# Window-attention transformer stage: block-band copies moved from ScalarE to DMAs, and five steps reordered

## The chip, the cores and the metric

The kernel runs on one core of one Trainium2 chip. Its engines work side by side, each through its own instructions in a fixed order, and meet only at semaphores: TensorE (PE, its weight loads PEld), VectorE (DVE), ScalarE (ACT), GpSimd (POOL) and SyncE (SP, which here only issues DMAs). The metric is the device time of one execution in microseconds (us), lower is better.

## The reference

The input is 4 sequences of 1024 tokens of width 128. Four blocks follow one another, each wrapped as `x = x + layernorm(block(layernorm(x)))`: a 7-wide local attention, a mixture of experts, a full attention with a Fourier bias, and a 6-layer transformer with window attention. Only the last one is touched by the change. Each of its layers computes, with 16 heads of 64, windows of 32 tokens and an inner width of 341:

```python
for i in range(DEPTH):                       # 6 layers
    x = attn_layer(shift_tokens(x), ...) + x
    x = ffn_layer(shift_tokens(x), ...) + x

def attn_layer(x, Wqkv, qs, ksc, Wo):
    q, k, v = split(x @ Wqkv)
    q = l2norm(q) * qs; k = l2norm(k) * ksc
    q = q * cos * scale + rotate_half(q) * sin * scale
    k = k * cos * inv   + rotate_half(k) * sin * inv
    # each window of 32 queries sees its own 32 keys and the 32 before them
    attn = softmax(where(mask, -max, q @ k.T * 8.0))
    return (attn @ v) @ Wo

def ffn_layer(x, g, bln, W1, b1, W2, b2):
    xn = (x - mean) / sqrt(var + 1e-05) * g + bln
    a, gate = split(xn @ W1 + b1)
    return a * gelu(gate) @ W2 + b2
```

`shift_tokens` moves the second half of the features by one token.

## The kernel before

`local_transformer_stage` works through the 4096 tokens in 32 tiles of 128, for 6 layers: 192 tiles. It is a software pipeline written out by hand. `run` calls one function `slot(n, u, k, live)` per engine and step n; an engine's instructions stand in the order of its slot function. A slot starts tile n and carries on older tiles: `a` is true where tile n exists, `s` for tile n-1, `f` for n-2, `g` for n-3. Slots come in pairs, u = 0 (here: the even slot) and u = 1 (the odd slot), since the feed-forward part works on two tiles at once, with its steps spread over `odd`, `even` and `late`. The loops in the middle of the stage have one pair as their body.

The path of a tile, by the names of tiles and by the lines of this kernel:

- TensorE multiplies `xin` by `wqkv` for q and k (L1150) into the PSUM banks `ring`; ScalarE copies them out to `qk_raw` (L1313), squares them (L1320).
- VectorE multiplies `qk_raw` by the cosine table into `qk_part` (L1454, q and k apart), GpSimd multiplies the swapped halves by the sine table into `qk_swap` (L1602, four instructions); VectorE adds both (L1477). VectorE sums the squares (L1468, L1472), GpSimd takes the power -0.5 (`rnorm`, L1609), VectorE scales `qk_part` with it in the next slot (L1504), which lets TensorE transpose it (L1165) and ScalarE copy out `qt` and `kt` (L1330).
- TensorE makes the scores `sp` (L1180, L1187). VectorE finds the maximum (L1484) and subtracts it (L1486, `probs`). ScalarE takes the exponential (L1341). VectorE sums (L1493) and inverts (L1497), GpSimd multiplies (L1592, `probs_n`).
- VectorE transposes the probabilities in 32x32 blocks (L1462 `own_t` for the window's own keys, L1463 `prev_t` for the keys before). The blocks go to the tile `band`: own_t's diagonal by four ScalarE copies (L1377), prev_t's by four DMAs from SyncE (L1079). TensorE multiplies `v` by the band (L1204, L1208), in two runs of instructions called `attended`.
- TensorE makes v (L1171); ScalarE loads the next `xin` (L1346) and copies v out (L1353). The last 32 rows of v go to `v_prev` by a DMA of SyncE (L1082), which the next v copy waits for (`v_carried`), since it overwrites what the DMA reads.
- Feed-forward, for two tiles: Wo (L1238), residual (L1545), centring (L1250), variance (L1261), `var_eps` (L1555), GpSimd's power and a diagonal matrix with it (L1584, L1586), its broadcast by TensorE (L1245), `xn` (L1537, L1540), W1 (L1271), gelu with its table load (L1397, L1401), `hid` (L1512), W2 (L1225), residual (L1523).

SyncE's slot waits for `blocks_ready` (after L1463), issues its band DMAs, waits for `pv_ready` (after L1208), and issues the v_prev DMA. `blocks` on VectorE waits, before it overwrites `own_t` and `prev_t`, until the copies and DMAs of the slot before are done.

## Time and profile before

| what | value |
|---|---|
| times of 3 runs | 7104.39, 7113.98, 7116.89 us |
| median | 7113.98 us |
| the profiled execution | 7104.39 us, its span 7102.6 us |
| PE busy | 5396.8 us (76%) |
| DVE busy | 4579.1 us (64%) |
| ACT busy | 3469.8 us (49%) |
| POOL busy | 3105.5 us (44%) |
| mean granted TensorE clock | 0.887 of full speed |

The shares are means over all four stages. GpSimd is nearly idle up to 3000 us; the transformer stage runs from there to about 7000 us, and there the shares differ: they are read from stretches of that stage alone. A timeline of one pair of slots shows the order of the work; it repeats with little change over the stage. An engine's idle time matters only where another engine then waits for it.

### The profile page before, as it was taken

The page shows a single profiled execution, that of the slowest core. Times are in us where ns is not written, and L with a number is a line of the kernel's source. Part 1 is how long each engine was busy: PE and PEld are TensorE (multiplying, and loading weights), DVE is VectorE, ACT ScalarE, POOL GpSimd, SP SyncE. Part 2 cuts the span into 40 slices and gives each one's busy share as a digit, 9 for nine tenths or more (in the row PEclk, how much of TensorE's full clock was granted, in tenths as well). Part 3 has the DMA queues.
Part 4 walks back from the last instruction along what each step waited for, and adds up shares of the span by engine and source line. Part 5 has one row for each costly group of instructions (what it writes and reads, how often), then busy time and mean ns, then how long its engine had stood idle before and what let it go on. Part 6 is the DMA issues. An engine that isn't in the chain of part 4 may idle for free. (4 is left out here: it accounts for less than half of the span.)

```text
span 7102.6 us, 149155 instructions
## 1 busy us (share of the span) xinstructions
PE 5396.8 (76%) x55030; PEld 3291.0 (46%) x55030; DVE 4579.1 (64%) x5698; ACT 3469.8 (49%) x5663; POOL 3105.5 (44%) x1391
## 2 busy tenths in 40 slices
PE   4736777187584848678888888888888888888886
PEld 3524444022121212245556555656565665656554
DVE  4352111342332414489998888888888888889995
ACT  0002222023131312266777677677776776777773
POOL 0000000000000000187777777777777777777773
PEclk8658888588696968899999999999999999999997
DMA  0000000300101010010001000100100010001001
GB/s 17 0 7 20 27 27 27 50 3 11 17 0 27 0 27 1 35 32 20 19 20 41 19 18 23 38 19 20 40 20 18 20 40 20 18 20 25 18 20 35
DMA packets 116571, 152.29 MB, mean 21 GB/s; under 512 B 28616, under 2 KB 67410, under 8 KB 114750
## 3 DMA queue, kind: packets, MB, share of 16 engines
q1 hardware_dynamic: 116448, 150.66, 9.4%
q8 instruction: 76, 1.25, 0.1%
q14 instruction: 47, 0.39, 0.0%
HBM read 63.67 MB, written 11.53 MB: 11 GB/s over the span
## 5 line engine op out<-in xcount | busy, mean ns | idle before, releaser
L1602 POOL TENSOR_TENSOR d_qk_swap<-d_qk_raw,d_rot 128x512 f32<-128x512 f32 x768 | 1329.0, 1761 | 13.5 <-ACT d_qk_raw L1313 13.4
L99 POOL TENSOR_TENSOR ln_post_rstd<-ln_post_var,neg_half 128x8 f32<-128x8 f32 x16 | 27.4, 1712 | 2918.2 <-DVE ln_post_var L80 2918.2
L1609 POOL TENSOR_TENSOR d_rnorm<-d_sq_clip,neg_half 128x32 f32<-128x32 f32 x192 | 1048.1, 5459 | 87.9 <-DVE d_sq_clip L1472 87.1
L866 DVE TENSOR_REDUCE c_mx<-c_ps 128x1 f32<-128x512 f32 (+3 forms) x768 | 417.3, 556 | 772.5 <-PE c_ps L737 768.6
L1454 DVE TENSOR_TENSOR d_qk_part<-d_qk_raw,d_rot 128x1024 f32<-128x1024 f32 x384 | 878.0, 2306 | 38.8 <-ACT d_qk_raw L1313 32.5
L834 ACT ACTIVATE c_pt<-c_ps 128x512 f32<-128x512 f32 (+1 forms) x640 | 354.5, 555 | 1116.6 <-PE c_ps L752 1114.7
L1592 POOL TENSOR_TENSOR d_probs_n<-d_probs,d_prec 128x1024 f32<-128x1024 f32 x192 | 545.0, 2839 | 626.3 <-DVE d_prec L1497 626.2
L1150 PE MATMUL d_ring<-d_wqkv,d_xin 128*128 (+1 forms) x1536 | 724.1, 612 | 71.4 <-ACT d_xin L1346 54.1
L1377 ACT ACTIVATE d_band<-d_own_t 32x512 f32<-32x512 f32 x768 | 482.2, 628 | 458.4 <-DVEq L1464 451.7
L766 PE MATMUL c_ps<-c_pt,c_vg 128*32 128x512 f32 (+3 forms) x1536 | 629.6, 507 | 4.7 <-DVE c_ots L871 4.7
L1238 PE MATMUL d_ff<-d_ot,d_wo 128*128 128x256 f32 x1536 | 389.2, 411 | 139.3 <-DVE x_all L1523 139.3
L1165 PE MATMUL d_ring<-ident,d_qk_part 128*128 128x128 f32 x3072 | 436.8, 300 | 57.7 <-DVE d_qk_part L1504 53.1
L1165 PEld LDWEIGHTS d_ring<-ident,d_qk_part 128*128 128x128 f32 x3072 | 389.2, 156 | 169.4 <-issue 116.5
L1468 DVE TENSOR_REDUCE d_sq_sum<-d_qk_sq 128x32 f32<-128x2048 f32 x192 | 438.9, 2286 | 38.8 <-issue 37.5
L1313 ACT ACTIVATE d_qk_raw<-d_ring 128x512 f32<-128x512 f32 x768 | 423.1, 590 | 78.0 <-PE d_ring L1150 74.4
L1150 PEld LDWEIGHTS d_ring<-d_wqkv,d_xin 128*128 128x128 f32 x1536 | 270.8, 191 | 403.5 <-issue 318.1
L1504 DVE TENSOR_TENSOR d_qk_part<-d_qk_part,d_rnorm 128x2048 f32<-128x2048 f32 x192 | 434.1, 2261 | 10.5 <-POOL d_rnorm L1609 10.5
L1477 DVE TENSOR_TENSOR d_qk_part<-d_qk_part,d_qk_swap 128x2048 f32<-128x2048 f32 x192 | 438.4, 2283 | 0.0
L1320 ACT ACTIVATE d_qk_sq<-d_qk_raw 128x1024 f32<-128x1024 f32 x384 | 408.1, 1063 | 3.1
L1238 PEld LDWEIGHTS d_ff<-d_ot,d_wo 128*128 128x128 f32 x1536 | 308.7, 206 | 205.3 <-issue 160.5
L557 DVE TENSOR_TENSOR b_part<-b_py,b_b 128x512 f32<-128x512 f32 x64 | 44.3, 692 | 529.3 <-PE b_py L452 529.3
L1171 PE MATMUL d_ring<-d_wqkv,d_xin 128*128 (+1 forms) x768 | 382.0, 620 | 0.9
(259 smaller groups left out, 9952.1 us busy)
## 6 DMA issues: line engine op xcount, KB each, us to landing
d_band<-d_prev_t SPq DMA_DIRECT2D x576, 64.0 KB, 2.0
d_v_prev<-d_v SPq DMA_DIRECT2D x191, 128.0 KB, 2.3
b_w<-in_L_ffn_w SPq DMA_DIRECT2D x64, 256.0 KB, 3.4
d_band_prev<-d_prev_t SPq DMA_DIRECT2D x192, 64.0 KB, 1.9
d_wqkv<-in_L_ffn_Wqkv SPq DMA_DIRECT2D x6, 1536.0 KB, 9.0
c_kp<-c_k_scratch SPq DMA_DIRECT2D x30, 256.0 KB
c_qp<-c_q_scratch SPq DMA_DIRECT2D x24, 256.0 KB
d_rot<-in_rot_base SPq DMA_DIRECT2D x6, 1024.0 KB, 8.0
```

What stands on the lines that cost most here:

```text
L766: mm = eng.matmul(ps[32 * hh:32 * hh + 32, OB, q0:q0 + nq], vg[:, kt, hh, :], pt[j % 4][:, col:col + nq], start=(opens and k == 0), stop=T ...
L1150: eng.matmul(ring[c % 3][:, :], xin[p][:, :], wqkv[:, bass.ds(par, 1), c * 512:(c + 1) * 512].rearrange("p l n -> p (l n)"), start=True, s ...
L1165: mm = eng.transpose(ring[(c + 1) % 3][:, j * P:(j + 1) * P], qk_part[1 - p][:, which, h:h + 2, :].rearrange("p h d -> p (h d)"), ident[:, :])
L1238: mm = eng.matmul(ff[:, 0, :], wo[:, c, :], ot[:, c, :, :].rearrange("p u t -> p (u t)"), start=(c == 0), stop=(c == 7))
L1377: eng.activation(band[p][r, w, :, :], own_t[r, :, :], ACT.Copy)
L1454: return eng.tensor_tensor(qk_part[p][:, which], qk_raw[:, which], rot[:, bass.ds(par, 1), which, 0, bass.ds(i, 1), :].rearrange("p l t d ...
L1468: eng.tensor_reduce(sq_sum[:], qk_sq[:].rearrange("p a h d -> p (a h) d"), AX.X, ALU.add)
L1477: eng.tensor_tensor(flat, flat, qk_swap[:].rearrange("p a h d -> p (a h d)"), ALU.add)
L1504: eng.tensor_tensor(heads, heads, rnorm[:, :].unsqueeze(2).broadcast_to((P, 2 * HEADS, DH)), ALU.mult).then_inc(rope_ready, 1)
L1592: eng.tensor_tensor(probs_n[:], probs[:], prec[:, :].unsqueeze(2).broadcast_to((P, HEADS, 2 * WIN)), ALU.mult).then_inc(pn_ready, 1)
L1602: mm = eng.tensor_tensor(qk_swap[:, which, :, out:out + hd], qk_raw[:, which, :, src:src + hd], rot[:, bass.ds(par, 1), which, 1, bass.ds( ...
L1609: eng.tensor_tensor(rnorm[:, :], sq_clip[:, :], neg_half[:, 0:2 * HEADS], ALU.pow).then_inc(rn_ready, 1)
```

## The change

Six places of `local_transformer_stage` change.

1. The four ScalarE copies of `own_t` into `band` are gone, with the semaphore `own_ready`. SyncE issues four more DMAs in their place, each ahead of the corresponding one of `prev_t`, so eight stand ahead of the v_prev DMA. TensorE's `attended` and VectorE's `blocks` wait for 128 instead of 64 counts of `band_ready` per slot.
2. ScalarE takes the exponential of an even slot's scores at the end of that slot, after the gelu, instead of in the next slot after the first two copies of `qk_raw`.
3. TensorE's broadcast of the reciprocal deviation stands ahead of `attended` in the even slot instead of behind it.
4. VectorE's `hid` (odd slot) stands ahead of the scaling by `rnorm` instead of behind it.
5. VectorE's `xn` (even slot) stands ahead of the sum of squares instead of behind it.
6. GpSimd's power and diagonal (even slot) stand behind `probs_n` instead of ahead of it.

```diff
@@ -986,7 +986,6 @@
         ss_ready, rn_ready, swap_ready, rope_ready = sem("ss_ready"), sem("rn_ready"), sem("swap_ready"), sem("rope_ready")
         s_ready, sub_ready, exp_ready, blocks_ready = sem("s_ready"), sem("sub_ready"), sem("exp_ready"), sem("blocks_ready")
         v_carried, pv_ready, ot_ready, added = sem("v_carried"), sem("pv_ready"), sem("ot_ready"), sem("added")
-        own_ready = sem("own_ready")
         rec_ready, pn_ready, band_ready = sem("rec_ready"), sem("pn_ready"), sem("band_ready")
         wo_ready, x1_ready, c_ready, csq_ready, cx_ready, var_done = (
             sem(s) for s in ("wo_ready", "x1_ready", "c_ready", "csq_ready", "cx_ready", "var_done"))
@@ -1075,6 +1074,7 @@
                             eng.wait_ge(pv_ready, n - 3)
                         for w in range(4):
                             r = slice(32 * w, 32 * w + 32)
+                            eng.dma_start(band[u][r, w, :, :], own_t[r, :, :]).then_inc(band_ready, 16)
                             to = band[u][32 * w - 32:32 * w, w, :, :] if w else band_prev[u][96:128, :, :]
                             eng.dma_start(to, prev_t[r, :, :]).then_inc(band_ready, 16)
                     if g:
@@ -1191,8 +1191,7 @@
 
                     def attended():
 
-                        eng.wait_ge(band_ready, 64 * (n - 2))
-                        eng.wait_ge(own_ready, n - 2)
+                        eng.wait_ge(band_ready, 128 * (n - 2))
                         eng.wait_ge(ot_ready, n - 3)
                         eng.wait_ge(v_carried, 16 * (n - 3))
 
@@ -1229,6 +1228,9 @@
                         turn(1)
                         turn(2)
                         turn(3)
+                    if even:
+                        eng.wait_ge(diag_ready, k - 2)
+                        eng.matmul(ff[:, 0, :], ones[:, :], rstd_diag[:].rearrange("p u t -> p (u t)"), start=True, stop=True).then_inc(bc_ready, 1)
                     if odd:
                         eng.wait_ge(wo_in, (layer(n - 5) + 1) * 16)
                         eng.wait_ge(ot_ready, n - 3)
@@ -1240,9 +1242,6 @@
                         mm.then_inc(wo_ready, 1)
                     if u == 0 and g:
                         attended()
-                    if even:
-                        eng.wait_ge(diag_ready, k - 2)
-                        eng.matmul(ff[:, 0, :], ones[:, :], rstd_diag[:].rearrange("p u t -> p (u t)"), start=True, stop=True).then_inc(bc_ready, 1)
                     if s:
                         scores()
                     if odd:
@@ -1335,9 +1334,8 @@
                             eng.wait_ge(wo_ready, k - 1)
                         eng.activation(ot[:, :, 1 - p, :], op[:], ACT.Copy).then_inc(ot_ready, 1)
 
-                    def exponent(m):
-
-                        eng.wait_ge(sub_ready, m + 1)
+                    def exponent():
+                        eng.wait_ge(sub_ready, n)
                         eng.activation(probs[:], probs[:], ACT.Exp, scale=8.0).then_inc(exp_ready, 1)
 
                     def values():
@@ -1355,9 +1353,6 @@
                     if a:
                         raw(0)
                         raw(1)
-                    if f and u == 1:
-                        exponent(n - 2)
-                    if a:
                         square(0)
                         raw(2)
                         raw(3)
@@ -1368,14 +1363,6 @@
                         turned(3)
                     if a:
                         square(1)
-                    if f:
-                        eng.wait_ge(blocks_ready, n - 1)
-                        if live(4):
-                            eng.wait_ge(pv_ready, n - 3)
-                        for w in range(4):
-                            r = slice(32 * w, 32 * w + 32)
-                            eng.activation(band[p][r, w, :, :], own_t[r, :, :], ACT.Copy)
-                        eng.drain().then_inc(own_ready, 1)
                     if g and u == 0:
                         attended()
                     if s:
@@ -1386,7 +1373,7 @@
                         eng.activation(cx_sq[:, :], ff[:, 1, :], ACT.Square).then_inc(csq_ready, 1)
                         eng.activation(cx[:, :], ff[:, 1, :], ACT.Copy).then_inc(cx_ready, 1)
                     if s and u == 1:
-                        exponent(n - 1)
+                        exponent()
                     if g and u == 1:
                         attended()
                     if s:
@@ -1400,6 +1387,8 @@
                             eng.wait_ge(w1_ready, 3 * (k - 3) + c + 1)
                             eng.activation(gate[0:w, c, :], ff_bank(c)[0:w, 0:FB], ACT.Gelu,
                                            bias=b1[0:w, bass.ds(par_f, 1), 3 + c:4 + c].rearrange("p l c -> p (l c)")).then_inc(gelu_ready, 1)
+                    if s and u == 0:
+                        exponent()
 
                 run(eng, slot, layer_start)
 
@@ -1457,8 +1446,7 @@
                     def blocks():
                         eng.wait_ge(pn_ready, n - 1)
                         if g:
-                            eng.wait_ge(band_ready, 64 * (n - 2))
-                            eng.wait_ge(own_ready, n - 2)
+                            eng.wait_ge(band_ready, 128 * (n - 2))
                         eng.transpose(own_t[:], probs_n[:, :, WIN:2 * WIN])
                         eng.transpose(prev_t[:], probs_n[:, :, 0:WIN])
                         eng.drain().then_inc(blocks_ready, 1)
@@ -1498,11 +1486,6 @@
 
                     if f and u == 0:
                         total()
-                    if s:
-                        eng.wait_ge(rn_ready, n)
-                        heads = qk_part[1 - p][:].rearrange("p a h d -> p (a h) d")
-                        eng.tensor_tensor(heads, heads, rnorm[:, :].unsqueeze(2).broadcast_to((P, 2 * HEADS, DH)),
-                                          ALU.mult).then_inc(rope_ready, 1)
                     if late:
                         par_f = eng.snap(parity(n - 7))
                         for c, (lo, w) in enumerate(FFC):
@@ -1512,6 +1495,11 @@
                             eng.scalar_tensor_tensor(out=hid[0:w, c, :], in0=ff_bank(c)[0:w, FB:2 * FB],
                                                      scalar=b1[0:w, bass.ds(par_f, 1), c:c + 1].rearrange("p l c -> p (l c)"), in1=gate[0:w, c, :],
                                                      op0=ALU.add, op1=ALU.mult).then_inc(hid_ready, 1)
+                    if s:
+                        eng.wait_ge(rn_ready, n)
+                        heads = qk_part[1 - p][:].rearrange("p a h d -> p (a h) d")
+                        eng.tensor_tensor(heads, heads, rnorm[:, :].unsqueeze(2).broadcast_to((P, 2 * HEADS, DH)),
+                                          ALU.mult).then_inc(rope_ready, 1)
                     if f and u == 1:
                         total()
                     if a:
@@ -1528,8 +1516,6 @@
                         cosine(1).then_inc(cos_done, 1)
                     if f:
                         blocks()
-                    if a:
-                        squares()
                     if even:
                         par_f = eng.snap(parity(n - 6))
                         eng.wait_ge(bc_ready, k - 2)
@@ -1538,6 +1524,8 @@
                         eng.drain()
                         gb = ln_gb[:, bass.ds(par_f, 1), :].rearrange("p l c -> p (l c)")
                         eng.tensor_scalar(xn[:, :], xn[:, :], gb[:, 0:1], gb[:, 1:2], ALU.mult, ALU.add).then_inc(xn_ready, 1)
+                    if a:
+                        squares()
                     if odd:
                         at = eng.snap(column(n - 5))
                         eng.wait_ge(wo_ready, k - 1)
@@ -1579,18 +1567,18 @@
                 def slot(n, u, k, live):
                     a, s, f = live(0), live(1), live(2)
                     even = u == 0 and live(6)
+                    if f:
+                        eng.wait_ge(rec_ready, n - 1)
+                        if live(3):
+                            eng.wait_ge(blocks_ready, n - 2)
+                        eng.tensor_tensor(probs_n[:], probs[:], prec[:, :].unsqueeze(2).broadcast_to((P, HEADS, 2 * WIN)),
+                                          ALU.mult).then_inc(pn_ready, 1)
                     if even:
                         eng.wait_ge(ve_ready, k - 2)
                         eng.tensor_tensor(rstd[:, :], var_eps[:, :], neg_half[:, 0:2], ALU.pow)
                         eng.drain()
                         eng.tensor_tensor(rstd_diag[:], ident[:, :].unsqueeze(1).broadcast_to((P, 2, P)), rstd[:, :].unsqueeze(2).broadcast_to((P, 2, P)),
                                           ALU.mult).then_inc(diag_ready, 1)
-                    if f:
-                        eng.wait_ge(rec_ready, n - 1)
-                        if live(3):
-                            eng.wait_ge(blocks_ready, n - 2)
-                        eng.tensor_tensor(probs_n[:], probs[:], prec[:, :].unsqueeze(2).broadcast_to((P, HEADS, 2 * WIN)),
-                                          ALU.mult).then_inc(pn_ready, 1)
                     if a:
                         par, i = eng.snap(parity(n)), eng.snap(n % TB)
                         if s:
```

SyncE, one even slot in the loop of the middle layers, before. The tile names are those of the list above, and `waits` names semaphores:

```order
L1075 REGISTER_ALU [waits d_blocks_ready]
L1079 DMA d_band_prev<-d_prev_t 32x512 [waits d_pv_ready]
L1079 DMA d_band<-d_prev_t 32x512 x3
L1081 REGISTER_ALU
L1082 DMA d_v_prev<-d_v 32x1024 [waits d_pv_ready]
```

and now:

```order
L1074 REGISTER_ALU [waits d_blocks_ready]
L1077 DMA d_band<-d_own_t 32x512 [waits d_pv_ready]
L1079 DMA d_band_prev<-d_prev_t 32x512
L1077 DMA d_band<-d_own_t 32x512
L1079 DMA d_band<-d_prev_t 32x512
L1077 DMA d_band<-d_own_t 32x512
L1079 DMA d_band<-d_prev_t 32x512
L1077 DMA d_band<-d_own_t 32x512
L1079 DMA d_band<-d_prev_t 32x512
L1081 REGISTER_ALU
L1082 DMA d_v_prev<-d_v 32x1024 [waits d_pv_ready]
```

Four DMAs from `own_t` have come between `blocks_ready` and the v_prev DMA, which keeps its place at the end of the slot.

TensorE, an even slot from the last of the transposes of q and k to the mask's product, before. Semaphores that begin with a_ or c_ are numbers freed by earlier stages and used again here:

```order
L1165 MATMUL d_ring<-ident,d_qk_part 128x128 [waits c_o_turned]
L1165 MATMUL d_ring<-ident,d_qk_part 128x128 x3
L1194 ISA
L1196 REGISTER_ALU [waits d_own_ready,d_band_ready]
L1197 REGISTER_ALU [waits d_ot_ready]
L1204 MATMUL d_op<-d_band,d_v 64x128 [waits d_v_carried]
L1204 MATMUL d_op<-d_band,d_v 64x128 x15
L1208 MATMUL d_op<-d_band_prev,d_v_prev 64x32 x16
L1244 ISA
L1245 MATMUL d_ff<-d_rstd_diag,d_ones 128x256 [waits d_diag_ready]
L1180 ISA [waits a_prod_used,d_sub_ready,c_o_turned]
L1180 MATMUL d_sp<-d_mask,d_ident_b 128x512 x2
```

and now:

```order
L1165 MATMUL d_ring<-ident,d_qk_part 128x128 [waits c_o_turned]
L1165 MATMUL d_ring<-ident,d_qk_part 128x128 x3
L1232 ISA
L1233 MATMUL d_ff<-d_rstd_diag,d_ones 128x256 [waits d_diag_ready]
L1194 ISA
L1195 REGISTER_ALU [waits d_band_ready]
L1196 REGISTER_ALU [waits d_ot_ready]
L1203 MATMUL d_op<-d_band,d_v 64x128 [waits d_v_carried]
L1203 MATMUL d_op<-d_band,d_v 64x128 x15
L1207 MATMUL d_op<-d_band_prev,d_v_prev 64x32 x16
L1180 ISA [waits a_prod_used,d_sub_ready,c_o_turned]
L1180 MATMUL d_sp<-d_mask,d_ident_b 128x512 x2
```

The broadcast L1245 (now L1233), which waits for GpSimd's diagonal, has moved from behind the 32 products of `attended` to ahead of them.

GpSimd, the start of an even slot, before:

```order
L1584 TENSOR_TENSOR d_rstd<-d_var_eps,neg_half 128x2 [waits d_ve_ready]
L1586 TENSOR_TENSOR d_rstd_diag<-ident,d_rstd 128x256
L1589 ISA
L1591 REGISTER_ALU [waits d_rec_ready]
L1592 TENSOR_TENSOR d_probs_n<-d_probs,d_prec 128x1024 [waits d_blocks_ready]
L1600 ISA [waits d_added]
```

and now:

```order
L1573 REGISTER_ALU [waits d_rec_ready]
L1574 TENSOR_TENSOR d_probs_n<-d_probs,d_prec 128x1024 [waits d_blocks_ready]
L1577 ISA
L1578 TENSOR_TENSOR d_rstd<-d_var_eps,neg_half 128x2 [waits d_ve_ready]
L1580 TENSOR_TENSOR d_rstd_diag<-ident,d_rstd 128x256
L1588 ISA [waits d_added]
```

The power and the diagonal stood ahead of the wait for `rec_ready` and of `probs_n`; they now stand between `probs_n` and the first of the four sine multiplies (L1602, now L1590).

## Rows read from the trace of the kernel before

The row of busy times gives the stretch and its length, then the busy us (x instructions) of PE, PEld, DVE, ACT and POOL, the granted TensorE clock, the DMA share and GB/s. In a timeline row the columns are the start in us, the length in us, engine, line, operation, output and inputs, count, and in brackets the idle time before it with what ended it.

**Rows 1.** Busy time by engine in one stretch.

```profile
5500.00:6000.00 500.00, 432.72 (x5834) 299.17 (x5833) 444.49 (x413) 354.99 (x577) 380.44 (x170) 0.96 0.11 27
```

**Rows 2.** The waits of 3100 to 7000 us: total, times, longest.

```profile
DVE d_var_eps L1555 <- PE d_ff L1261: 137.0, 94, 4.4
...
PE d_op L1271 <- DVE d_xn L1540: 63.5, 73, 0.9
...
ACT d_v L1353 <- DMA d_v_prev<-d_v: 47.9, 88, 1.7
```

**Rows 3.** Timeline of one pair, 5900 to 5942 us (start, length): SyncE and v_prev.

```profile
5918.28 0.66 DVE L1463 STREAM_TRANSPOSE d_prev_t<-d_probs_n 128x512 f32<-128x512 f32 x1
5919.08 2.54 ACT L1377 ACTIVATE d_band<-d_own_t 32x512 f32<-32x512 f32 x4 [2.58 <-DVEq L1464]
5919.14 0.51 SPq L1079 DMA_DIRECT2D d_band_prev<-d_prev_t  x1
5919.70 1.86 SPq L1079 DMA_DIRECT2D d_band<-d_prev_t  x3
5921.68 0.51 SPq L1082 DMA_DIRECT2D d_v_prev<-d_v  x1
5923.26 0.29 ACT L1346 ACTIVATE d_xin<-x_all 128x128 f32 x1
5924.08 1.08 ACT L1353 ACTIVATE d_v<-d_ring 128x512 f32<-128x512 f32 x2 [0.53 <-DMA d_v_prev<-d_v]
```

**Rows 4.** The same timeline: from the gelu to the softmax sum.

```profile
5925.18 1.28 ACT L1397 ACT_TABLE_LOAD   x1
5926.58 0.82 ACT L1401 ACTIVATE d_gate<-d_op,d_b 128x256 f32<-128x256 f32 x2
5927.30 0.46 ACT L1401 ACTIVATE d_gate<-d_ff,d_b 85x256 f32<-85x256 f32 x1
5927.83 2.28 DVE L1504 TENSOR_TENSOR d_qk_part<-d_qk_part,d_rnorm 128x2048 f32<-128x2048 f32 x1
5930.03 0.87 DVE L1512 SCALAR_TENSOR_TENSOR d_hid<-d_op,d_b,d_gate 128x256 f32<-128x256 f32 x2
5930.04 1.06 ACT L1341 ACTIVATE d_probs<-d_probs 128x1024 f32<-128x1024 f32 x1
5930.81 0.47 DVE L1512 SCALAR_TENSOR_TENSOR d_hid<-d_ff,d_b,d_gate 85x256 f32<-85x256 f32 x1
5931.21 1.20 DVE L1493 TENSOR_REDUCE d_psum_row<-d_probs 128x16 f32<-128x1024 f32 x1
```

**Rows 5.** The same timeline: GpSimd beside VectorE's two-input multiplies.

```profile
5908.57 0.70 POOL L1584 TENSOR_TENSOR d_rstd<-d_var_eps,neg_half 128x2 f32<-128x2 f32 x1 [2.16 <-DVE d_var_eps L1555]
5909.41 0.61 POOL L1586 TENSOR_TENSOR d_rstd_diag<-ident,d_rstd 128x256 f32<-128x256 f32 x1
5910.69 3.75 POOL L1592 TENSOR_TENSOR d_probs_n<-d_probs,d_prec 128x1024 f32<-128x1024 f32 x1 [0.66 <-DVE d_prec L1497]
5912.59 5.14 DVE L1454 TENSOR_TENSOR d_qk_part<-d_qk_raw,d_rot 128x1024 f32<-128x1024 f32 x2
5914.39 6.95 POOL L1602 TENSOR_TENSOR d_qk_swap<-d_qk_raw,d_rot 128x512 f32<-128x512 f32 x4
5921.76 5.43 POOL L1609 TENSOR_TENSOR d_rnorm<-d_sq_clip,neg_half 128x32 f32<-128x32 f32 x1 [0.42 <-DVE d_sq_clip L1472]
5922.92 2.29 DVE L1477 TENSOR_TENSOR d_qk_part<-d_qk_part,d_qk_swap 128x2048 f32<-128x2048 f32 x1
5936.73 1.27 DVE L1454 TENSOR_TENSOR d_qk_part<-d_qk_raw,d_rot 128x1024 f32<-128x1024 f32 x1
```

**Rows 6.** The same timeline: TensorE in the even slot.

```profile
5912.81 2.00 PE L1165 MATMUL d_ring<-ident,d_qk_part 128*128 128x128 f32 x16 [0.23 <-DVE d_qk_part L1504]
5917.68 0.70 PE L1245 MATMUL d_ff<-d_rstd_diag,d_ones 128*128 128x256 f32 x2
5920.24 1.98 PE L1171 MATMUL d_ring<-d_wqkv,d_xin 128*128 x4
```


## The prediction

> **What bounds the kernel now.** I read the busy times of a stretch first. In the transformer stage VectorE is busy 444 of 500 us (89%), TensorE 433, GpSimd 380, ScalarE 355 [rows 1]. VectorE is the engine to look at, and 11% of its time is open. The list of waits says what for: of some 41.5 us per pair of slots (3900 us hold 94 pairs, by the count of `var_eps`) only 137.0 / 94 = 1.46 us is a long wait, for TensorE's variance in the odd slot [rows 2]; the rest is small gaps. So a pair lasts as long as VectorE's list of work plus its waits. Anything that becomes ready later than VectorE reaches it adds to every pair, and anything that shortens VectorE's own instructions is gained 94 times.
>
> Then I read one pair in the timeline; below, times are us after 5900. Two things there matter. First, a row of the v copies says that ScalarE already waits 0.53 us for the v_prev DMA [rows 3], and it did so in 88 pairs, 47.9 us in all [rows 2]: this DMA is just in time. Second, VectorE's two-input multiplies and GpSimd's do not run side by side. The two cosine products take 5.14 us from 12.59, though one alone takes 1.27, and GpSimd's `probs_n` before them stretches over 3.75 us from 10.69 [rows 5]. One waits out the other: `probs_n` ends at 14.44, the first cosine product then runs for about 1.1 (till 15.5), the first sine product goes between, and the second cosine product ends at 17.73.
>
> **The change part by part.** *The copies.* Four ScalarE copies of 2.54 us per slot go [rows 3]. They stand where ScalarE has time: after them it waits for TensorE's scores and v, so I count nothing for them. In their place SyncE issues four DMAs ahead of v_prev. In the even slot VectorE's transposes end at 18.94, the first DMA starts at 19.14, v_prev's at 21.68: four issues cost 2.54, that is 0.63 each, of which 0.51 is the issue itself. v is copied out 2.40 us after v_prev's issue (24.08) [rows 3]. With eight issues ahead v_prev starts 5.08 us after the first one and the v copy begins 0.20 + 5.08 + 2.40 = 7.68 us after the transposes end: 26.62, if these stay at 18.94. In the odd slot v_prev waits for `attended`, which comes later than eight issues take, so nothing is added there. `blocks` and `attended` of the next slot come over 10 us after the last DMA is issued, so the doubled count of `band_ready` costs them nothing.
>
> *GpSimd's power and diagonal behind `probs_n`, TensorE's broadcast first.* The pair took 0.84 + 0.61 = 1.45 us from 8.57, in idle time [rows 5]. Now it begins at 14.44, where the first cosine product takes its turn. The power then runs from 15.5 to 16.2. A power instruction does not shut VectorE out for its whole length: the addition L1477 begins 1.16 us into the 5.43 us of `rnorm` and still takes 2.29 [rows 5], as the same size does elsewhere. So the second cosine product follows at 15.45 with no sine product in between and ends at 16.72, 1.0 us earlier than 17.73. The diagonal (0.61) comes after it and is ready at 17.3. The transposes end 1.0 us earlier too, at 17.94. TensorE, free at 14.81 [rows 6], waits 2.5 us for the diagonal, broadcasts at 17.4 and then does `attended` (2.87 from 14.81 to 17.68) and, with the broadcast, the scores (2.56 from 17.68 to 20.24): v begins at 17.4 + 0.54 + 2.87 + 2.02 = 22.8, against 20.24, and is done at 24.8. Behind that ScalarE loads xin (0.29 [rows 3]) and copies v: not before about 25.4 with the hand-over.
>
> The Trainium skill (SBUF — State Buffer, section "SBUF: two separate sides") says that the port pair which VectorE and GpSimd share is an exclusive lock, held for the full instruction. The trace bears out the lock for multiplies and not for the power. By the rule in full the power would hold the second cosine product up for 0.70 more; the gain of 1.0 would shrink to 0.3 and the sum below would be 135 us instead of 70.
>
> *The v copy decides.* By the DMA it begins at 17.94 + 7.68 = 25.62, by TensorE at 25.4. So 25.62, against 24.08. Behind it on ScalarE stand the gelu's table load and the three gelus: they end 3.68 us after the v copy's start (27.76 - 24.08) [rows 3, 4], now at 29.30. VectorE's `hid` now stands ahead of the scaling and meets this: VectorE would come there at about 26.9 and the last `hid` cannot start before 29.35. Before, the scaling (2.20 from 27.83 to 30.03) ran while the gelus ended [rows 4]; that cover is gone. Then 0.40 for the last `hid` and 2.20 for the scaling: the softmax sum starts at 29.35 + 0.40 + 2.20 = 31.95, against 31.21. That is +0.74 us per pair.
>
> *The exponential.* Now right behind the gelus, 1.28 for the table and 1.06: done at 31.64, in time for 31.95, but with 0.3 us to spare; behind it wait the copies of `qk_raw`, done at 32.7, before the cosine product at 33.85. TensorE's fourth q,k product waits for the first of them (32.2), W2 follows till 34.8, and VectorE's residual wants it at about 36.6. All covered by one to two us.
>
> *`xn` before the squares.* It ends TensorE's waits of 63.5 / 94 = 0.68 us per pair for `xn` [rows 2], which is worth nothing while v is late. `rnorm` begins when the sine products end, about 22.1, and ends at 27.5; the scaling comes at 29.8. `hid` ahead of the scaling makes W2 earlier, but its taker is VectorE itself.
>
> *The sum.* The wait for the variance stays: the chain from L1545 to it is untouched. The price of the v copy's delay is bounded by 0.74 (port gain 1.0) and 1.74 (no port gain); below, it is bounded by the gain with every delay covered, -1.0. I take 0.8, near the first, as the rows give the port gain directly. 94 pairs x 0.8 = 75 us on the profiled execution's 7104.4: 7179. That execution is 0.13% below the median of the runs shown, 7114; 7114 + 75 = 7189. I say 7185.
>
> **The rivals.** *Port gain lost.* If the power or the diagonal takes its turn between the cosine products (or VectorE is held up elsewhere by sine products that now run later, for instance at `xn`), the pair loses 1.4 to 1.74 us: 130 to 165 us, 7240 to 7280. For it: GpSimd would take its turn as the sine product did. Against it: `rnorm` and L1477.
>
> *Faster: the v copy is not late enough.* It decides at a v copy at 24.88 (25.62 - 0.74). The DMA side comes there if an issue costs 0.54 instead of 0.63; the 0.51 of one issue [rows 3] makes that thinkable. TensorE's side must come there too, which needs the power to run at 14.44 without waiting for the first cosine product (diagonal at 15.9, v copy at 24.0). With both, the port gain of up to 1.0 remains: 94 us, 7020. Against it: four issues in a row took 0.63 in both slots.
>
> *Nothing to measure.* The freed ScalarE, the port gain and the delay cancel within 0.15 us per pair: 7100 to 7128.
>
> **How the numbers follow.** A measurement of this kernel tells about 0.2% (14 us) from no change. Forecast (+0.5 to +1.4 per pair, 7160 to 7245) 0.5; port gain lost 0.25; cancelled 0.1; faster 0.15. So slower 0.75, same 0.1, faster 0.15. The range runs from 7100, below which only the faster case lies, to 7280, the end of the no-gain case.
>
> **What would show it.** In the new timeline: v_prev issued 5.1 us after the first band DMA in the even slot; the v copy's wait for it or for TensorE grown; TensorE waiting about 2.5 us for the diagonal; the cosine pair at about 4.1 us instead of 5.14; VectorE waiting 1.5 to 2 us for the gelu at `hid`, a wait that is absent now. Wrong would be: no wait at `hid`, issues nearer 0.5 us apart, or a pair of slots under 41 us.

## The result and the profile after

The changed kernel takes 7317.98 us (7299.09 to 7330.76, 4 runs) against 7112.22 us: 2.9% slower, ratio 1.0288 with an interval of 1.0262 to 1.0316. The profiled execution took 7311.83 us, its span is 7309.8 us. Forecast were 7185 us and a range up to 7280. The direction was right; of the 206 us only a good third was counted.

The line of busy times over the whole execution, and the row of the same stretch as [rows 1]:

```profile
PE 5516.9 (75%) x55030; PEld 3401.9 (47%) x55030; DVE 4515.6 (62%) x5698; ACT 2992.9 (41%) x4895; POOL 3221.5 (44%) x1391
```
```profile
5500.00:6000.00 500.00, 421.65 (x5596) 291.58 (x5594) 414.39 (x392) 282.48 (x465) 380.37 (x162) 0.95 0.16 38
```

In this stretch no engine is busier than before: VectorE 414 of 500 us instead of 444, and TensorE 422 instead of 433. ScalarE lost its copies, 282 instead of 355. VectorE and TensorE wait more. Over the whole execution, though, TensorE is busy 5516.9 us against 5396.8 before, with the same 55030 matmul instructions: the same work took it 120 us longer. The list of waits of 3100 to 7200 us (total us, times, longest) says where; these are its lines on VectorE, TensorE and the v copy that matter here, and they answer to [rows 2]:

```profile
DVE d_hid L1495 <- ACT d_gate L1388: 230.6, 93, 4.7
PE d_ff L1233 <- POOL d_rstd_diag L1580: 208.3, 92, 2.4
PE d_ring L1150 <- ACT d_qk_raw L1312: 191.6, 93, 3.5
DVE d_var_eps L1543 <- PE d_ff L1260: 158.7, 94, 3.2
...
ACT d_v L1351 <- DMA d_v_prev<-d_v: 10.6, 7, 3.3
```

Three waits are new: VectorE's for the gelu at `hid` (2.5 us in 93 pairs), TensorE's for the diagonal (2.3 us in 92) and for the first `qk_raw` copy (2.1 us in 93). Gone are TensorE's for `xn` and its 162.7 us for `hid` ahead of W2, and all but 10.6 us of ScalarE's wait for the v_prev DMA; TensorE's wait ahead of Wo fell from 135.5 to 36.6 us. That DMA is later than before, and still ScalarE waits for it in only 7 slots: something else is later.

One pair in the timeline, the even slot (start, length; `var_eps`, the pair's start, is at 6020.64, so 112.3 us lie between these times and those of the prediction). First what answers to [rows 5] and [rows 6]:

```profile
6024.90 4.06 DVE L1443 TENSOR_TENSOR d_qk_part<-d_qk_raw,d_rot 128x1024 f32<-128x1024 f32 x2
6026.70 1.68 POOL L1578 TENSOR_TENSOR d_rstd<-d_var_eps,neg_half 128x2 f32<-128x2 f32 x1
6028.52 0.91 POOL L1580 TENSOR_TENSOR d_rstd_diag<-ident,d_rstd 128x256 f32<-128x256 f32 x1
6029.40 4.96 POOL L1590 TENSOR_TENSOR d_qk_swap<-d_qk_raw,d_rot 128x512 f32<-128x512 f32 x4
6029.49 0.70 PE L1233 MATMUL d_ff<-d_rstd_diag,d_ones 128*128 128x256 f32 x2 [2.37 <-POOL d_rstd_diag L1580]
6030.12 3.14 PE L1203 MATMUL d_op<-d_band,d_v 128*64 128x128 f32 x32
6033.19 1.54 PE L1207 MATMUL d_op<-d_band_prev,d_v_prev 32*64 32x32 f32 x32
6034.41 2.29 DVE L1465 TENSOR_TENSOR d_qk_part<-d_qk_part,d_qk_swap 128x2048 f32<-128x2048 f32 x1
6034.56 7.43 POOL L1597 TENSOR_TENSOR d_rnorm<-d_sq_clip,neg_half 128x32 f32<-128x32 f32 x1 [0.20 <-DVE d_sq_clip L1460]
```

The cosine pair takes 4.06 us instead of 5.14, and TensorE waits 2.37 us for the diagonal. Then comes what nobody counted: `attended` takes 4.6 us, from 30.12 to 34.73, its parts 3.14 and 1.54 us where before and in the odd slot they take 1.97 and 1.12. Then what answers to [rows 3] and [rows 4]:

```profile
6030.38 0.51 SPq L1077 DMA_DIRECT2D d_band<-d_own_t  x1
6035.44 0.51 SPq L1082 DMA_DIRECT2D d_v_prev<-d_v  x1
...
6039.11 0.31 ACT L1344 ACTIVATE d_xin<-x_all 128x128 f32 x1 [1.65 <-PE d_ring L1171]
6039.32 1.06 ACT L1351 ACTIVATE d_v<-d_ring 128x512 f32<-128x512 f32 x2
6042.41 0.88 DVE L1495 SCALAR_TENSOR_TENSOR d_hid<-d_op,d_b,d_gate 128x256 f32<-128x256 f32 x2 [2.99 <-ACT d_gate L1388]
6045.79 1.21 DVE L1481 TENSOR_REDUCE d_psum_row<-d_probs 128x16 f32<-128x1024 f32 x1
6045.98 0.69 PE L1150 MATMUL d_ring<-d_wqkv,d_xin 128*128 x1 [2.06 <-ACT d_qk_raw L1312]
```

v_prev goes out 5.06 us after the first band DMA, as forecast. By the 2.40 us of the prediction it is there at about 37.8 (an estimate), but v is copied only at 39.32, when TensorE has v ready. The rest follows that copy as counted: VectorE waits 2.99 us at `hid`, and the softmax sum starts 6.47 us after the v copy (6.33 in the prediction).

The same trace by stretches (stretch, length, then busy us of PE, PEld, DVE, ACT, POOL, the granted clock, DMA share, GB/s):

```profile
6025.00:6027.10 2.10, 1.98 (x16) 1.71 (x16) 2.10 (x1) 2.10 (x5) 2.10 (x2) 1.00 0.00 0
6027.10:6029.50 2.40, 0.03 (x2) 0.01 (x1) 2.40 (x3) 1.71 (x3) 2.26 (x3) 1.00 0.00 0
6029.50:6032.00 2.50, 2.50 (x26) 2.17 (x28) 1.75 (x5) 0.00 (x0) 2.50 (x3) 0.75 0.11 26
6032.00:6034.70 2.70, 2.70 (x45) 2.33 (x42) 2.62 (x4) 0.00 (x0) 2.50 (x3) 0.60 0.41 97
6034.70:6037.00 2.30, 2.29 (x133) 1.71 (x132) 2.10 (x2) 1.07 (x2) 2.30 (x1) 1.00 0.58 132
```

TensorE stands still from 27.1 to 29.5. Behind that the granted clock is 0.75 and 0.60 of full speed, a mixture of its two levels (1.2 and 2.4 GHz), and it is back at 1.00 from 34.7 on. In the kernel before, `attended` had the full clock: it took 3.09 us (1.97 and 1.12) in 85 of the 86 pairs of 3500 to 7180 us. But the low clock was there too, in a place that the pair of the prediction does not show. Ahead of Wo, TensorE already waited 2.07 or 2.08 us in 33 of these pairs, and in 15 of them Wo then took 5.3 to 5.4 us instead of 3.69. One of them, in the kernel before:

```profile
5398.27 5.38 PE L1238 MATMUL d_ff<-d_ot,d_wo 128*128 128x256 f32 x16 [2.07 <-DVE x_all L1523]
```
```profile
5398.40:5401.00 2.60, 2.60 (x10) 2.12 (x11) 2.39 (x4) 0.29 (x1) 2.60 (x2) 0.73 0.00 0
```

In all, Wo was slow in 20 of the 86 pairs (median pair 41.75 us, against 41.09 where it took 3.69).

### The profile page after: what moved, and what is told of

The parts are those of the page before. It is cut to its first block and busy times, and to the rows that moved or that the text cites. A ratio compares the mean times of both kernels' runs of the same rounds, so it can differ in the third digit from the quotient of the medians.

```text
span 7309.8 us, 148489 instructions
## 1 busy us (share of the span) xinstructions
PE 5516.9 (75%) x55030; PEld 3401.9 (47%) x55030; DVE 4515.6 (62%) x5698; ACT 2992.9 (41%) x4895; POOL 3221.5 (44%) x1391
## 5 line engine op out<-in xcount | busy, mean ns | idle before, releaser
L1597 POOL TENSOR_TENSOR d_rnorm<-d_sq_clip,neg_half 128x32 f32<-128x32 f32 x192 | 1234.3, 6429 | 82.1 <-DVE d_sq_clip L1460 81.9
L1590 POOL TENSOR_TENSOR d_qk_swap<-d_qk_raw,d_rot 128x512 f32<-128x512 f32 x768 | 1150.1, 1528 | 14.4 <-ACT d_qk_raw L1312 14.4
L1150 PE MATMUL d_ring<-d_wqkv,d_xin 128*128 (+1 forms) x1536 | 765.7, 632 | 265.0 <-ACT d_qk_raw L1312 195.2
L1443 DVE TENSOR_TENSOR d_qk_part<-d_qk_raw,d_rot 128x1024 f32<-128x1024 f32 x384 | 782.3, 2056 | 46.8 <-issue 27.6
L1203 PE MATMUL d_op<-d_band,d_v 128*64 128x128 f32 x6144 | 458.0, 312 | 0.0
L1165 PE MATMUL d_ring<-ident,d_qk_part 128*128 128x128 f32 x3072 | 414.7, 289 | 47.4 <-DVE d_qk_part L1501 45.2
L1165 PEld LDWEIGHTS d_ring<-ident,d_qk_part 128*128 128x128 f32 x3072 | 368.4, 150 | 165.4 <-issue 120.3
L1203 PEld LDWEIGHTS d_op<-d_band,d_v 128*64 128x64 f32 x6144 | 402.6, 157 | 65.2 <-issue 64.5
L1335 ACT ACTIVATE d_ot<-d_op 128x1024 f32<-128x1024 f32 x192 | 196.5, 1024 | 545.9 <-PE d_op L1207 545.8
L1171 PE MATMUL d_ring<-d_wqkv,d_xin 128*128 (+1 forms) x768 | 383.3, 622 | 0.7
L1240 PE MATMUL d_ff<-d_ot,d_wo 128*128 128x256 f32 x1536 | 352.5, 383 | 40.2 <-DVE x_all L1511 40.2
```

What stands on the lines that cost most here:

```text
L1150: eng.matmul(ring[c % 3][:, :], xin[p][:, :], wqkv[:, bass.ds(par, 1), c * 512:(c + 1) * 512].rearrange("p l n -> p (l n)"), start=True, s ...
L1165: mm = eng.transpose(ring[(c + 1) % 3][:, j * P:(j + 1) * P], qk_part[1 - p][:, which, h:h + 2, :].rearrange("p h d -> p (h d)"), ident[:, :])
L1203: eng.matmul(op[r:r + 64, h // 2, :].rearrange("p (w t) -> p w t", t=WIN), v_sb[1 - p][:, h * DH:(h + 1) * DH], band[1 - p][:, :, at, :], ...
L1443: return eng.tensor_tensor(qk_part[p][:, which], qk_raw[:, which], rot[:, bass.ds(par, 1), which, 0, bass.ds(i, 1), :].rearrange("p l t d ...
L1590: mm = eng.tensor_tensor(qk_swap[:, which, :, out:out + hd], qk_raw[:, which, :, src:src + hd], rot[:, bass.ds(par, 1), which, 1, bass.ds( ...
L1597: eng.tensor_tensor(rnorm[:, :], sq_clip[:, :], neg_half[:, 0:2 * HEADS], ALU.pow).then_inc(rn_ready, 1)
```

## The experiments

Theory A after this reading: the prediction's sum stands, and the rest is TensorE's clock behind its new waits. Rivals: the DMAs cost more than counted; `attended` is disturbed by the band DMAs, which now run beside it; the wait for the diagonal is everything.

**1. The broadcast put back.**

```diff
-  (ahead of attended, even slot)  wait diag_ready; matmul broadcast
+  (behind attended, even slot)    wait diag_ready; matmul broadcast
```

> The changed kernel with one step put back: TensorE's broadcast stands behind `attended` again in the even slot, so TensorE does not wait for GpSimd's diagonal there. Theory A (the clock): the part of the loss that the prediction missed is TensorE's granted clock, which fell to 0.60 and 0.75 after the wait of 2.4 us for the diagonal, so that `attended` took 4.5 us instead of 2.9. Without the wait only the late v_prev DMA is left, the sum of the prediction: +0.74 us per pair, about 7180 to 7200 us. Rival B (the DMAs decide everything, by more than was counted): it stays within 30 us of the changed kernel, 7290 to 7330. Rival C (the wait is all of it, the DMA is hidden): 7010 to 7120.

Measured: 7277.91 us, ratio 1.0228 (1.0211 to 1.0246). Neither figure. The even slot is as predicted. The v copy waits for its DMA and begins 17.15 us after `var_eps` (at 6003.80 here); the prediction had 5925.62 - 5908.33 = 17.29. Further on in the same pair:

```profile
6020.95 1.08 ACT L1351 ACTIVATE d_v<-d_ring 128x512 f32<-128x512 f32 x2 [2.52 <-DMA d_v_prev<-d_v]
6027.63 2.00 PE L1150 MATMUL d_ring<-d_wqkv,d_xin 128*128 x2 [3.46 <-ACT d_qk_raw L1312]
6029.42 2.32 PE L1224 MATMUL d_ff<-d_hid,d_w 128*128 128x256 f32 x6
6032.19 0.98 DVE L1511 SCALAR_TENSOR_TENSOR x_all<-d_ff,d_b,y_all 64x256 f32 x2
6033.20 2.29 DVE L1443 TENSOR_TENSOR d_qk_part<-d_qk_raw,d_rot 128x1024 f32<-128x1024 f32 x1
6041.72 3.45 PE L1203 MATMUL d_op<-d_band,d_v 128*64 128x128 f32 x32
```
```profile
6024.20:6027.60 3.40, 0.00 (x0) 0.00 (x0) 3.40 (x5) 3.37 (x6) 0.96 (x1) 1.00 0.00 0
6027.60:6029.40 1.80, 1.77 (x2) 0.77 (x3) 1.30 (x2) 1.77 (x3) 0.34 (x1) 0.54 0.00 0
6029.40:6031.70 2.30, 2.30 (x9) 1.81 (x8) 2.24 (x1) 0.75 (x2) 2.30 (x2) 0.62 0.00 0
...
6040.90:6043.50 2.60, 2.55 (x20) 2.08 (x22) 2.53 (x3) 0.92 (x3) 2.60 (x1) 0.59 0.32 76
```

TensorE stands still for 3.4 us, as its fourth q,k product waits for the `qk_raw` copy that now stands behind the exponential. The clock is 0.54 and 0.62 behind it, W2 takes 2.32 us instead of about 1.5, the residual L1511 starts at 32.19, 0.16 us after the end of the first cosine product instead of right behind it, and the second cosine product misses its turn at the lock and takes 2.29 us instead of 1.28. After the next stop `attended` of the odd slot runs at 0.59. That happened in 12 of 37 pairs of 4200 to 5900 us, which took about 44.7 us. Of the others, 9 took 41.9 us, as counted, and 12 took 43.1, with W2 at 2.77 us and the second cosine product at 1.76. This left a new question: clock, or the turn alone?

**2. The power and the diagonal put back.**

```diff
-  (GpSimd, even slot)  probs_n; power; diagonal
+  (GpSimd, even slot)  power; diagonal; probs_n
```

> The changed kernel with GpSimd's power and diagonal put back ahead of `probs_n`; TensorE's broadcast stays ahead of `attended`. The diagonal is then ready before TensorE asks, so no wait and full clock, but a sine product comes between the two cosine products again (5.14 us instead of 4.06) and the block transposes end 1.0 us later. Theory A: the v copy then hangs on the v_prev DMA alone, at 18.94 + 7.68 = 26.6 us into the pair instead of 24.1, less 0.9 of slack: +1.7 us per pair, 7260 to 7290 us. Rival C (the wait for the diagonal is all of the loss): 7100 to 7130.

Measured: 7342.81 us, ratio 1.0322 (1.0302 to 1.0342), the slowest of these four, though TensorE does not wait for the diagonal. So that wait is not all of the loss, and the moved power has a use: it keeps a sine product from between the cosines, whose pair is at 5.14 us again in this run. The time is some 50 to 80 us more than expected. Part of it was seen, not all explained: the scaling waited for `rnorm` in 72 pairs, 39.1 us in all, and the stop ahead of the fourth product was there. How the rest divides stays open.

**3. v_prev ahead of the band DMAs.**

```diff
 (SyncE, even slot)
+  wait pv_ready; DMA v_prev
   wait blocks_ready; 8 band DMAs
-  wait pv_ready; DMA v_prev
```

> The changed kernel, with SyncE issuing v_prev's DMA ahead of the eight band DMAs in the even slot, so that the v copy no longer hangs on it. Theory A: nearly nothing changes, as TensorE, made late by its wait and its clock, decides the v copy (39.3 by TensorE, 37.8 by the DMA in the pair read): 7280 to 7320 us. Rival B (the queue of eight DMAs is the cause of the loss): the loss goes, 7100 to 7150.

Measured: 7302.16 us, ratio 1.0257 (1.0236 to 1.0277), as expected. With TensorE as late as it is, v_prev's late place in the queue costs next to nothing: 16 us, close to the noise.

**4. TensorE kept busy while it waits.**

```diff
 (TensorE, even slot)
+  wait ve_ready
+  8 x matmul(ff, center, center)     # overwritten by the broadcast
   wait diag_ready; matmul broadcast
   attended()
```

> The changed kernel, with eight matmuls of 128x128 by 128 columns whose result nobody reads put on TensorE ahead of its wait for the diagonal: it waits as long as before but is busy meanwhile (8 x about 0.27 = 2.2 us). Theory A (the clock falls because TensorE stood still): `attended` of the even slot takes 1.97 + 1.12 us again and the time falls to that of the predicted sum, 7180 to 7210 us. Rival D (`attended` is slow because the band DMAs, which now run beside it, disturb it): no change, 7290 to 7330, with `attended` at 3.1 us still.

Measured: 7221.94 us, ratio 1.0150 (1.0130 to 1.0170): 96 us faster than the changed kernel by work that nobody needs. The timeline of one even slot:

```profile
5018.18 1.95 PE L1234 MATMUL d_ff<-d_center 128*128 128x128 f32 x16
5020.71 0.70 PE L1236 MATMUL d_ff<-d_rstd_diag,d_ones 128*128 128x256 f32 x2 [0.58 <-POOL d_rstd_diag L1583]
5021.34 1.97 PE L1203 MATMUL d_op<-d_band,d_v 128*64 128x128 f32 x32
5023.24 1.12 PE L1207 MATMUL d_op<-d_band_prev,d_v_prev 32*64 32x32 f32 x32
```

The useless products end at 20.13, the broadcast waits 0.58 us for a diagonal that is as late as in the changed kernel (the broadcast starts 8.85 us after `var_eps` in both), and `attended` is back at 1.97 and 1.12 us, though the band DMAs still run beside it. The rival of disturbed matmuls falls.

**5. The DMAs alone.**

```diff
 (kernel before)
-  ScalarE: 4 copies own_t -> band
+  SyncE:   4 DMAs own_t -> band, ahead of v_prev's
```

> The kernel before with part 1 of the change alone: the four ScalarE copies become four DMAs ahead of v_prev's. Theory A: in the even slot v_prev goes out 2.5 us later and the v copy begins at 26.6 instead of 24.1. In the old order the exponential stands behind the gelus and two copies of `qk_raw`, ended at 31.10 and fed a sum that began at 31.21; it now ends at about 33.7, so the pair loses 2.5 us: 7320 to 7380 us, more than the whole change costs. Rival C (the DMAs are hidden and the reordered steps are the loss): 7100 to 7150.

Measured: 7401.66 us, ratio 1.0422 (1.0403 to 1.0440), the dearest kernel of all, 292 us over before. Three rows of one pair:

```profile
5021.10 1.08 ACT L1352 ACTIVATE d_v<-d_ring 128x512 f32<-128x512 f32 x2 [3.74 <-DMA d_v_prev<-d_v]
5028.15 1.22 DVE L1483 TENSOR_REDUCE d_psum_row<-d_probs 128x16 f32<-128x1024 f32 x1 [2.37 <-ACT d_probs L1340]
5033.80 5.38 PE L1237 MATMUL d_ff<-d_ot,d_wo 128*128 128x256 f32 x16 [2.57 <-DVE x_all L1513]
```

ScalarE waits 3.74 us for v_prev's DMA, VectorE 2.37 for the exponential. Some 50 us more than the 240 expected; TensorE's wait ahead of Wo grew to 2.57 us and Wo behind it takes 5.38 us instead of 3.69, at a granted clock of 0.62 and 0.75. Wo was slow in 73 of 81 pairs, against 20 of 86 before. That the clock makes up the difference is argued, not tested in this run. The changed kernel costs less than its first part alone: its reordered steps together take back part of the price. Which of them does it was not tested.

**6. The change without the DMAs.**

```diff
 (changed kernel)
-  SyncE:   4 DMAs own_t -> band, ahead of v_prev's
+  ScalarE: 4 copies own_t -> band
```

> The changed kernel with part 1 put back: the four ScalarE copies instead of the four DMAs, all five reorderings kept. Theory A: v_prev is early, and TensorE's wait for the diagonal with the low clock behind it decides the v copy. A pair with full clock loses some 0.5 us, one with the low clock about 2.1: with two thirds of the pairs at the low clock 7240 to 7310 us. Rival B (the queue of DMAs is what costs): 7050 to 7130.

Measured: 7268.90 us, ratio 1.0225 (1.0206 to 1.0243), as expected. So both branches are long: with either one alone the time is some 160 us above before (experiments 1 and 6), and with both 206, which fits two branches side by side of which the later one decides. Both 160s hold the stop behind the moved exponential as well; the next experiment takes it out. Putting v_prev first gave back 16 us, taking the DMAs away 49; where the other 33 lie, no run here shows.

**7. The broadcast put back, and TensorE busy ahead of its other new wait.**

```diff
 (TensorE)
-  (ahead of attended, even slot)  wait diag_ready; matmul broadcast
+  (behind attended, even slot)    wait diag_ready; matmul broadcast
+  odd slot: wait sub_ready; 11 x matmul(sp, center, center)   # overwritten by the scores
   odd slot: wait qk_evac; fourth q,k product
```

> The changed kernel with the broadcast behind `attended` again, and with eleven matmuls of 128x128 by 128 columns whose result nobody reads, on TensorE ahead of its wait for the first `qk_raw` copy in the odd slot (11 x about 0.27 = 3.0 us), where it stood still for 3.5 us. The run with the broadcast alone put back gave 7278 us where 7180 to 7200 was expected: its even slot was as counted (the sum starts 0.8 us late), but from there to the next variance it took 19.5 us instead of 18.3, with slow matmuls and the second cosine product at 2.29 us in 12 of 37 pairs. Theory A (that is the clock again, falling while TensorE waits behind the moved exponential): with TensorE busy there the second half of the pair is at 18.3 again, 7180 to 7210 us. Rival E (the cosine product lost its turn for another reason, and the slow matmuls follow from it): no change, 7260 to 7290.

Measured: 7181.91 us, ratio 1.0104 (1.0086 to 1.0122). That is 96 us less than experiment 1. `attended` was slow in none of 39 pairs and the second cosine product kept its turn in all of them. The rival falls: the lost turn followed from the clock.

**8. The whole change, TensorE busy ahead of both new waits.**

```diff
 (TensorE)
+  odd slot: wait sub_ready; 7 x matmul(sp, center, center)
   odd slot: wait qk_evac; fourth q,k product
+  even slot: wait ve_ready; 8 x matmul(ff, center, center)
   even slot: wait diag_ready; matmul broadcast
```

> The changed kernel with every step as it is, and with matmuls whose result nobody reads put ahead of both of TensorE's new waits: eight ahead of the wait for the diagonal (even slot), seven ahead of the wait for the first `qk_raw` copy (odd slot), 128x128 by 128 columns each. With the first alone it took 7222 us. Theory A (the clock that falls behind each of the two waits is all that the prediction missed): about 7180 to 7200 us, the predicted sum. Rival (something else is left): 7215 to 7230.

Measured: 7186.61 us, ratio 1.0103 (1.0087 to 1.0118). Over the 7111.3 us of before in these runs that is 75 us, the prediction's sum. Its median pair is 41.98 us long against 41.21 before: +0.77. The granted clock:

```profile
5000.00:6000.00 1000.00, 901.76 (x12152) 650.08 (x12151) 849.64 (x805) 579.06 (x947) 777.29 (x331) 0.99 0.16 39
```

It is 0.99 where the changed kernel has 0.94, and the kernel before 0.97. So the 75 us are not a like for like: this kernel is also free of the low clock ahead of Wo that before has in 20 pairs. By the medians of 41.75 and 41.09 us given with the result that is worth some 20 x 0.66 = 13 us (an estimate). The median pairs are the better comparison, and no run here puts useless products into the kernel before.

**9. Only the lock, used on purpose.** The other runs tested what the change costs; these ask whether its one gain, the cosine pair, is to be had without its price.

```diff
 (kernel before; GpSimd, even slot)
   wait added
+  wait cos_done (both cosine products)
   4 sine products
```

> The kernel before with one wait added: in the even slot GpSimd starts its four sine products only when both cosine products of VectorE are done, so no sine product goes between them. Theory A (a lock between two-input instructions of the two engines, won by turn): the cosine pair takes 4.06 us instead of 5.14, GpSimd ends its sines at the same time as before (4 x 1.2 from 16.7 against 6.95 from 14.4), v_prev's DMA goes out 1.1 us earlier with the transposes, and each pair gains 0.8 to 1.1 us: 7010 to 7040 us, faster than before. Rival (the two only share bandwidth, or the wait makes `rnorm` late): no gain, 7100 to 7150.

Measured: 7088.99 us, ratio 0.9974 (0.9964 to 0.9984): faster, but by 21 us and not by 80. Neither figure.

```profile
5899.06 4.06 DVE L1454 TENSOR_TENSOR d_qk_part<-d_qk_raw,d_rot 128x1024 f32<-128x1024 f32 x2
5903.67 4.95 POOL L1604 TENSOR_TENSOR d_qk_swap<-d_qk_raw,d_rot 128x512 f32<-128x512 f32 x4 [2.77 <-DVE d_qk_part L1454]
5908.58 5.47 POOL L1611 TENSOR_TENSOR d_rnorm<-d_sq_clip,neg_half 128x32 f32<-128x32 f32 x1
5914.08 2.29 DVE L1504 TENSOR_TENSOR d_qk_part<-d_qk_part,d_rnorm 128x2048 f32<-128x2048 f32 x1 [0.35 <-POOL d_rnorm L1611]
```

The cosine pair took 4.06 us as expected. But the sines started 0.6 us after it (2.77 us after `probs_n`), `rnorm` therefore began only at 8.58, and the scaling waited for it at 14.08.

**10. The sines wait for the first cosine product only.**

```diff
 (kernel before; GpSimd, even slot)
   wait added
+  wait cos_half (first cosine product, a new semaphore)
   4 sine products
```

> The kernel before with one wait added: in the even slot GpSimd starts its four sine products when VectorE's first cosine product is done, and no longer when both are (that gave 7089 us, 21 less than before: the cosine pair fell to 4.06 us, but the sines began 0.6 us after it, and `rnorm` ended 0.35 us late for its reader). Now the second cosine product has its turn already when the sines ask, and they start right behind it, 0.6 us earlier. Theory A: 0.7 to 0.9 us per pair, 7030 to 7050 us. Rival (the sines still get the turn between the cosines, or `rnorm` and the addition L1477 collide and `rnorm` takes 7.4 us): 7085 to 7140.

Measured: 7084.43 us, ratio 0.9962 (0.9948 to 0.9976). A miss: 27 us gained, not 70.

```profile
5909.30 1.08 DVE L1473 TENSOR_SCALAR d_sq_clip<-d_sq_sum 128x32 f32<-128x32 f32 x1
```

The cosine pair takes 4.05 us here too. The sines come earlier than in experiment 9, and now run into VectorE's clip of the squares, one input and one small output, which takes 1.08 us instead of 0.18. Most of the gain moved from one instruction to the next. The median pair is 40.86 us against 41.20.

**11. The same with `hid` ahead of the scaling.**

```diff
 (experiment 10; VectorE, odd slot)
-  scaling by rnorm; hid x 3; total
+  hid x 3; scaling by rnorm; total
```

> As the run with the wait on the first cosine product, and with `hid` ahead of the scaling by `rnorm` as in the change. `rnorm` then has 1.2 us more time. Theory A in its plain form gives another 0.2 us per pair, 7010 to 7030 us. But TensorE's transposes then end earlier against VectorE's residual (L1523), so its wait ahead of Wo grows from 2.1 to some 2.5 to 3 us; if the clock falls behind it as it did behind the waits of 2.4 and 2.6 us, Wo takes 5.4 us instead of 3.7 and the run is slower than its twin, 7080 to 7160 us. I lean to the second.

Measured: 7128.93 us, ratio 1.0025 (1.0016 to 1.0034): slower than its twin by 44 us and than before by 18.

```profile
5082.69 6.71 PE L1239 MATMUL d_ff<-d_ot,d_wo 128*128 128x256 f32 x16 [3.08 <-DVE x_all L1524]
```

TensorE waits 3.08 us ahead of Wo, 1.0 more than before, and Wo takes 6.71 us in this pair, the longest seen; it took 5.07 us or more in 81 of 86 pairs. Whether that is the clock, the next experiment tests.

**12. As 11, and TensorE busy ahead of Wo.**

```diff
 (TensorE, odd slot)
+  wait sub_ready; 8 x matmul(sp, center, center)   # overwritten by the scores
   wait x2_ready; 8 Wo products
```

> As the run with the wait on the first cosine product and `hid` ahead of the scaling (7129 us, its Wo products at 5.1 to 6.7 us instead of 3.7 after waits of 2.6 to 3.1 us), with eight matmuls of 128x128 by 128 columns whose result nobody reads ahead of TensorE's wait before Wo. Theory A (the clock is what that order costs): Wo takes 3.7 us again and the run is below its twin without the reordering, 7040 to 7080 us, the fastest here. Rival (the order itself is worse): 7110 to 7140.

Measured: 7062.83 us, ratio 0.9934 (0.9920 to 0.9948), the fastest kernel here, 0.66% under the kernel before.

```profile
5078.73 1.95 PE L1236 MATMUL d_sp<-d_center 128*128 128x128 f32 x16
5081.97 3.69 PE L1243 MATMUL d_ff<-d_ot,d_wo 128*128 128x256 f32 x16 [1.29 <-DVE x_all L1528]
```

Wo is at 3.69 us, and the granted clock of 5000 to 6000 us is 1.00, against 0.95 in its twin without the useless work: the order of experiment 11 lost by the clock of TensorE. The gain over experiment 10 is 22 us. How it divides between `hid` and the useless products is not shown: experiment 10 itself had a slow Wo in 26 of 86 pairs, and no run has the products without `hid` moved. The median pairs of the two, 40.72 and 40.86 us, leave little for `hid`.

## Why the prediction was wrong

*The late v_prev DMA* was right and to the size: 5.06 us from the first band DMA where 5.08 stood; in experiment 1 the v copy 17.15 us into the pair where 17.29 stood. Experiment 5 shows what it costs with nothing else changed.

*The port gain* was right: 4.06 us, and the cosine pair ended 1.08 us earlier (28.96 against 5917.73 + 112.31 = 6030.04), the transposes behind it as well. So was the turn: the power waited out the first cosine product and did not keep the second one waiting. The full rule of the Trainium skill (SBUF — State Buffer, "SBUF: two separate sides"), a lock for the full instruction, would have made the pair 4.8 us (an estimate, 4.06 and the power's 0.70); the trace shows 4.06. The lock itself is there, in both directions: GpSimd's four sines take 6.95 us beside the cosine products and 4.96 without them, as the cosine pair takes 5.14 and 4.06.

*TensorE's wait for the diagonal* was right in size, 2.37 us where 2.5 stood.

*The step that failed* is the next one: "then does `attended` (2.87 ...)", with v ready for ScalarE at 25.4. I priced the work behind the wait with durations from a trace in which TensorE had the full clock there. With the clock at 0.75 and 0.60 it took 4.53 us up to the next product, and v was copied at 39.32 - 112.31 = 27.0, not 25.6. By the rest of the chain, which held, that is +1.4 on +0.8: the +2.2 us that the pair read shows. It did not happen in every pair: of 84 pairs of 3500 to 7180 us 46 had the slow `attended`, with a median of 43.39 us, and 38 the fast one, with 42.00, which is before's 41.20 and the forecast 0.8. Experiment 4 shows the cause: with TensorE busy during the same wait, `attended` took 1.97 and 1.12 us and 96 us went. Why the clock falls behind this wait in one pair and not in the next stays open.

*"All covered by one to two us"*, said of the moved exponential, failed in the same way. The copies were in time, but the new stop of 2.1 us (3.4 in experiment 1) ahead of the fourth product took the clock with it, and then W2, the residual and a turn at the lock. In the changed kernel W2 took over 2 us in 54 of these pairs; in the 33 of them with a fast `attended` that cost nothing (median pair 41.98), in the 21 with a slow one a further 1.0 us (44.40 against 43.37). Together the two stops cost 7318 - 7187 = 131 us, 96 by the first (experiment 4) and 35 by the second, and the counted part is 75. That 75 meets the forecast's 75 so well is in part luck, as the two kernels compared there differ in clock as well.

None of the rivals had this. The range was too narrow since every one of its ends was a sum of durations at one clock, read from one pair. The sign was in the rows: the granted clock of 0.96 in [rows 1] is not 1.00, and other pairs of the same trace had Wo at 5.38 us behind a wait of 2.07.

## What to carry to other kernels

When a change gives TensorE a new wait of some us, price the work behind it also at the low clock, in the slot after it too, even if the wait itself is hidden. A product that nobody reads, put ahead of such a wait, is a cheap test of this and here even a gain; it has to end before the wait does, or it adds to it. Look for the low clock in the trace of the kernel before as well, and over many pairs: one pair at full clock says nothing of the next. And what stands in one DMA queue behind the added ones counts more than the transfers: four issues of 0.63 us raised the share of the DMA engines only from 0.11 to 0.16 and cost 292 us in experiment 5, the slower Wo included.

## What the runs showed of the hardware

- TensorE's clock fell behind stops of 2.37 us (0.75 and 0.60), 3.4 us (0.54 and 0.62) and ahead of Wo (3.69 us of work became 5.38 after 2.07 us in the kernel before and after 2.57 in experiment 5, and 6.71 after 3.08 in experiment 11). After the same stops in other pairs it did not fall: in 38 of 84 pairs of the changed kernel, and in 18 of 33 of the kernel before. With matmuls in the stop whose result nobody reads, the clock of 5000 to 6000 us was 0.99 and 1.00 (experiments 8 and 12).
- GpSimd's power of 128x32 takes 5.43 us. When VectorE's two-input addition starts just before it, it takes 7.43: it waits for the addition. The other way round the addition is not held up (2.29 at most, in all 189 cases of the kernel before in which it starts during a power).
- The lock also meets VectorE's one-input clip (`sq_clip`) from SBUF to SBUF: 1.08 us instead of 0.18 beside GpSimd's sines. The Trainium skill (SBUF — State Buffer, "SBUF: two separate sides") names instructions in a two-port mode beside those with two inputs. The trace shows the clip held up; in which mode it runs, no row says.
